# Matmuls of constants at five waits of TensorE in an eight-core transformer kernel

### What does this kernel compute?

```python
x = x + 0.5 * moe(layernorm(x))      # router of 3 layers, top 2 of 8 experts, capacity 40
x = x + window_attention(layernorm(x))
x = x + 0.5 * moe(layernorm(x))
x = x + 0.5 * quantised_ffn(layernorm(x))
x = x + resonance_attention(layernorm(x))   # tanh of cosines, gates, no softmax
x = x + 0.5 * quantised_ffn(layernorm(x))

# in moe:
h = relu(x @ rW1 + rb1)
h = relu(h @ rW2 + rb2)
scales = softmax(h @ rW3 + rb3)
topk_scales, topk_experts = top_k(scales, 2)
pos = exclusive_cumsum(one_hot(topk_experts))      # place of each token in its expert
hh = relu(dispatched @ eW1 + eb1)
out = sum(topk_scales * (hh @ eW2 + eb2)[expert, pos])
```

### What was edited?

A table says how many matmuls each of five places gets, and `idle_matmuls` picks the places: the first router2, the first stack1_t, both experts, and the last prefix and the last dispatch ahead of each experts. There, once the bank is free, TensorE multiplies the bfloat16 identity with a broadcast of bfloat16 ones, 512 columns each time, into the bank, and then waits for its data and runs the step's own matmuls, which overwrite the bank. In prefix, dispatch, experts and stack1_t the wait for the bank now comes ahead of the wait for the data. The count is 10 + 9 + 2 x (4 + 3 + 4) = 41.

```diff
+IDLE_MATMULS = {"prefix": 4, "dispatch": 3, "experts": 4, "stack1_t": 9, "router2": 10}
+
+def idle_matmuls(steps):
+
+    at, last = {}, {}
+    for step, s, n in steps:
+        if step == "experts":
+            at[(step, s, n)] = IDLE_MATMULS[step]
+            for one in ("prefix", "dispatch"):
+                at[last[one]] = IDLE_MATMULS[one]
+        elif step in ("router2", "stack1_t") and step not in last:
+            at[(step, s, n)] = IDLE_MATMULS[step]
+        last[step] = (step, s, n)
+    return at
...
+                def stay_awake(step, s, n, i):
+
+                    wait_free(pe, step, s, n, i)
+                    for _ in range(IDLE.get((step, s, n), 0)):
+                        pe.matmul(cols(step, s, n, i, 0, PSF), ident_b[:, :],
+                                  ones_b[:, None, :].to_broadcast([P, PSF // P, P]), start=True, stop=True,
+                                  skip_group_check=True)
...
                 def router2(s, n):
-                    wait_free(pe, "router2", s, n, 0)
+                    stay_awake("router2", s, n, 0)
...
                 def prefix(s, n):
+                    stay_awake("prefix", s, n, 0)
                     pe.wait_ge(chosen_ready[s], n + 1)
-                    wait_free(pe, "prefix", s, n, 0)
...
                 def dispatch(s, n):
-                    pe.wait_ge(place_ready[s], n + 1)
-                    pe.wait_ge(xn_split[s], n + 1)
                     for b in range(NB):
-                        wait_free(pe, "dispatch", s, n, b)
+                        stay_awake("dispatch", s, n, b)
+                        pe.wait_ge(place_ready[s], n + 1)
+                        pe.wait_ge(xn_split[s], n + 1)
...
                 def experts(s, n):
+                    stay_awake("experts", s, n, E // EG)
                     for one in range(STREAMS):
                         for b in range(NB):
                             wait_read(pe, "dispatch", one, n, b)
                     for i in range(E + SKEW):
                         if i < E:
-                            wait_free(pe, "experts", s, n, E // EG + i)
+                            if i:
+                                wait_free(pe, "experts", s, n, E // EG + i)
...
                 def stack1_t(s, n):
+                    stay_awake("stack1_t", s, n, 0)
                     pe.wait_ge(pads_set[s], 5)
```

More of the change, by code:

```diff
@@ L195, in macaron_kernel @@
     PLAN = bank_plan(STEPS)
+    IDLE = idle_matmuls(STEPS)
     ctx = ExitStack()
```

### What does the profiler show before the change?

How to read it: one execution, slowest core, us unless ns; L and a number is a source line. 1 busy time by engine, 2 the same in 40 slices (tenths; PEclk the granted TensorE clock), 3 DMA queues, 4 the chain that set the end, 5 groups by cost and what they waited for, 6 DMA issues and landing times.

```text
span 359.6 us, 6954 instructions; the slowest of 8 cores (354.8 to 359.6 us)
## 1 busy us (share of the span) xinstructions
PE 329.3 (92%) x2608; PEld 264.3 (73%) x2608; DVE 211.9 (59%) x633; ACT 185.1 (51%) x399; POOL 74.2 (21%) x162
## 2 busy tenths in 40 slices
PE   2499988999879999999999988999988999999996
PEld 2399977987556566666699978997877885566585
DVE  2765487358869775304376478346879721344585
ACT  2446423353683445676753432252253667999731
POOL 5110215003500000001000116201158614502000
PEclk9889999999999999999999996999989655999999
DMA  7980000000000000000000000000000000000001
GB/s 178 334 281 21 3 1 2 0 3 0 2 0 2 0 3 0 2 2 2 1 2 0 2 2 0 3 1 2 0 2 1 0 2 0 2 3 2 0 16 45
DMA packets 3216, 8.24 MB, mean 23 GB/s; under 512 B 240, under 2 KB 2416, under 8 KB 2800
## 3 DMA queue, kind: packets, MB, share of 16 engines
q1 hardware_dynamic: 3184, 7.81, 7.0%
HBM read 7.28 MB, written 0.52 MB: 22 GB/s over the span
## 4 chain that ended last, share of the span: by engine, by line
PE 73%; DVE 10%; ACT 9%; issue 3%; DMA 2%; SPq 0%; POOL 0%; ACTq 0%; DVEq 0%
PE psum L525 6%; PE psum L526 6%; PE psum L528 6%; PE psum L638 5%; PE psum L753 5%; PE psum L731 5%; PE psum L626 4%; PE psum L664 4%; PE psum L513 4%; PE psum L895 4%; PE psum L505 4%; PE psum L709 3%; PE psum L882 3%; PE psum L818 2%; DMA x<-x_dram 2%
## 5 line engine op out<-in xcount | busy, mean ns | idle before, releaser
L1204 POOL TENSOR_TENSOR rstd<-var_eps,minus_half 128x2 f32<-128x2 f32 (+1 forms) x24 | 19.2, 803 | 183.5 <-DVE var_eps L1316 183.2
L1537 DVE TENSOR_REDUCE big_r<-psum 128x4 fp32r<-128x1024 f32 x32 | 37.9, 1221 | 14.3 <-PE psum L716 14.3
L525 PE MATMUL psum<-big_r,rW_halves 128*128 128x256 f32 x128 | 38.2, 299 | 4.9 <-DVE big_r L1358 4.9
L526 PE MATMUL psum<-big_r,rW_halves 128*128 128x256 f32 x128 | 36.8, 288 | 0.0
L528 PE MATMUL psum<-big_r,rW_halves 128*128 128x256 f32 x128 | 36.8, 288 | 0.0
L525 PEld LDWEIGHTS psum<-big_r,rW_halves 128*128 128x128 f32 x128 | 25.1, 196 | 5.4 <-DVE rW_halves L1373 4.9
L709 PE MATMUL psum<-kT_r,qT_r 128*128 128x512 f32 x64 | 22.8, 438 | 3.0 <-ACT kT_r L1128 1.0
L526 PEld LDWEIGHTS psum<-big_r,rW_halves 128*128 128x128 f32 x128 | 25.2, 197 | 0.0
L528 PEld LDWEIGHTS psum<-big_r,rW_halves 128*128 128x128 f32 x128 | 25.2, 197 | 0.0
L731 PE MATMUL psum<-qT_r,kT_r 128*128 128x256 f32 x128 | 23.0, 302 | 0.0
L1062 ACT ACTIVATE hid<-psum 128x1024 f32<-128x1024 f32 x16 | 16.4, 1026 | 12.7 <-PE psum L753 11.4
(11 more groups left out here) (211 smaller groups left out, 821.8 us busy)
## 6 DMA issues: line engine op xcount, KB each, us to landing
w_expert<-w_expert_dram SPq DMA_DIRECT2D x2, 2048.0 KB, 19.1
kT<-w_router_dram SPq DMA_DIRECT2D x1, 1024.0 KB, 8.3
qT<-w_quantised_dram SPq DMA_DIRECT2D x1, 576.0 KB, 22.6
w_dense<-w_dense_dram SPq DMA_DIRECT2D x1, 544.0 KB, 22.5
x<-x_dram SPq DMA_DIRECT2D x4, 128.0 KB, 9.3
out_dram<-x SPq DMA_DIRECT2D x4, 128.0 KB, 2.0
kT<-w_router_dram SPq DMA_DIRECT2D x1, 256.0 KB, 4.0
w_small<-w_small_dram SPq DMA_DIRECT2D x1, 105.5 KB, 4.1
```

The lines of the kernel that those rows point to most:

```text
L525: pe.matmul(o, weights[0], high, start=start, stop=False)
L526: pe.matmul(o, weights[1], high, start=False, stop=False)
L1204: pool.tensor_tensor(rstd[s][:, 0:rows, :], var_eps[s][:, 0:rows, :], minus_half[:, 0:rows, :], ALU.pow) \
L1537: dve.tensor_reduce(qs[s][:, t, 4 * m:4 * m + 4, USED:USED + 1], cols("row_max", s, n, 0, 0, 2 * PSF).rearrange("p (g k) -> p g k", g=KV), ...
```

### How long did it take before?

| What | Value |
|---|---|
| time, median of 3 runs | 361.62 us (361.36 to 361.96) |
| the profiled execution's own time | 361.56 us |
| its span (core 2, the slowest) | 359.6 us |
| spans of the 8 cores | 354.8 to 359.6 us |
| PE busy | 329.3 us (92%), 2608 matmuls |
| DVE, ACT, POOL busy | 211.9, 185.1, 74.2 us |
| share of PE in the chain that ended last | 73% |
| PE's granted clock by slices of 9 us: under 0.9 in | the 2nd and 3rd (0.8), the 25th (0.6, from 216 us), the 30th (0.8, from 261 us), the 32nd to 34th (0.6, 0.5, 0.5, from 279 to 306 us) |

### What did the forecast say?

TensorE was taken to set the pace, at half clock after three waits. Gains of 3 + 3 + 6.7 less 1 us made 11.7 us, about 350 us; with a third of the gain off, 353.5 us, range 346.5 to 360 us.

### What happened to the run time?

Faster: a run takes 1.4% less time than it did.

| What | Before | After |
|---|---|---|
| time, median of 10 runs each | 361.87 us (359.55 to 362.77) | 356.17 us (354.61 to 359.05) |
| ratio, 95% interval | | 0.9863 (0.9829 to 0.9896) |
| the profiled execution's own time | 361.56 us | 355.79 us |
| spans of its 8 cores | 354.8 to 359.6 us | 347.8 to 353.5 us |
| mean granted clock, by core | 0.943 to 0.962 | 0.971 to 0.995 |

The kernel became 5.7 us faster. TensorE is busy for as long as before, with 41 matmuls more: what they added, the rest of its work saved at a higher clock.

The account below looks back on a forecast made before the run.

Parts of the forecast that it names:

- the wait of 4.65 us: Core 2's wait at the first router2; the prediction read the half clock in 15 to 20 us as following it.
- The start, put at 3 us: Start of the kernel: if the clock holds, 6 us at half clock become 3, a gain of about 3 us.
- the estimated 2.2: Time in us forecast for the ten added matmuls at the first router2, at 0.22 us each, inside a 4.65 us wait.
- The second experts, put at 3 us: Second experts: if the clock holds with the added matmuls, a gain of about 3 us.
- The delay in the first round, put at 1 us: First round's eleven matmuls, where the clock did not fall: part of them is pure delay, a loss of 1 us.
- The stretch from 281 to 303 us, put at 6.7 us: Last 13 us gain near 3.7 us, capped by ScalarE; the 9 us before, also at low clock, gain 3 us.
- The full sum: All places together: 3 + 3 + 6.7 - 1 = 11.7 us gained, so about 350 us.
- a third was taken off it: Deduction from the gain for waits on VectorE and ScalarE and because one lasting fall on the slowest core is enough.
- The prediction's rival: Clock falls all the same through gaps left or tiny matmuls; fillers only delay by some 2 us, 363.6 us; slower 0.10.

### Why the prediction came out right, and what was off in its sum

**What the gain is.** The prediction said that TensorE's clock is low behind waits and that matmuls of constants in them keep it up. That is shown. With no matmul added and the waits in their new order, the cores took 357.4 us, like the 357.05 us of the kernel before on that chip, where the change has 352.3 us (median spans of the cores with a mean clock of 0.94 or more, which leaves out those held at 0.81). From 216 to 223 us the clock was 0.52 to 0.54 before on cores 1 and 2 and is 1.00 after. The main cause of the 5.7 us is this clock: 2.4 for 1.2 GHz at the start, at the second experts, and for part of the stretch from the first stack into the resonance stage.

At the start one reading was off: the wait of 4.65 us did not cost TensorE its clock. In both kernels the router's matmuls ahead of that wait already begin 0.21 us apart, which is the pace of 1.2 GHz. There the ten matmuls raised the clock; at the other places they kept it.

The Trainium skill, page "TensorE: Matmul & The Clock Gate", section "What's actually happening", has 1.2 GHz as the default state, which activity lifts. The traces agree: the ten matmuls added at the start took 3.74 us where nine at full clock took 2.10 us, and on core 2 matmuls of the router behind them begin 0.12 us apart (15.54 and 15.66 us), for 0.21 us ahead of the ten (9.78 and 9.99 us).

**The start, put at 3 us.** Without the ten at router2 alone the first experts start 2.5 us later and the cores end 2.05 us later; against the kernel before, the step after the first experts starts 1.7 us earlier (75.8 for 77.5 us). A part is lost: on core 2 the clock fell again at 16.6 us, where VectorE had made TensorE wait for 1.39 and 0.65 us. The ten took 3.74 us and not the estimated 2.2, since the clock was low when they began; the wait of 4.65 us still hid all of it, with 1.39 us of waiting left.

**The second experts, put at 3 us.** Timelines of core 1, before and after:

```profile
219.08 5.17 PE L626 MATMUL psum<-kT,w_expert 128*128 128x160 f32 x24 [0.66 <-ACT kT L992]
224.09 1.25 PE L638 MATMUL psum<-hid,w_expert 128*128 128x160 f32 x8
```

```profile
216.92 3.44 PE L654 MATMUL psum<-kT,w_expert 128*128 128x160 f32 x24
221.42 1.32 PE L666 MATMUL psum<-hid,w_expert 128*128 128x160 f32 x8 [1.06 <-DVE hid L1509]
```

The first 24 matmuls gained 1.73 us, and a new wait on VectorE took 1.06 of it back, which the prediction did not have. Against the kernel before, the lead grew here from 1.7 us (the step after the first experts) to 2.6 us (the experts' second product), by 0.9 us. Taking the eleven out in both rounds costs more: 0.9 us at the first matmul of the second experts, 2.4 us at their second product, 2.85 us at the end of a core. On two of its eight cores the clock was then low for 10 us here, longer than on all but one core of the kernel before. Why the two comparisons differ is open; the term was right by the second and too large by the first.

**The delay in the first round, put at 1 us.** It is about zero: without these eleven the kernel took 356.18 us for 356.17. The experts then start 0.6 us earlier and wait 0.91 us for VectorE, where the wait is 0.34 us with the eleven.

**The stretch from 281 to 303 us, put at 6.7 us: the term that was mis-sized.** The prediction summed it as if the clock held once the wait at stack1_t was filled. It held on 2 of 8 cores of the profile. On the other six the first stack ran at full speed (1.98 us for 16 transposes), but a wait of 0.9 us ahead of the second stack, not among the five places, was followed by 1.2 GHz until 291 to 294 us. What this costs can be read across cores: the resonance stage takes 50.9 us where the clock stays up, 54.6 to 55.0 us after a fall of some 10 us, 58.1 us after the long one of the kernel before. In the kernel before three cores had the long one and set the time; the five others had a shorter one and took 54.1 to 54.4 us. With the nine no core of the profile had the long one, which is worth 3.5 us on the cores that set the time; without the nine alone the cores took 2.95 us longer, but some of them were 1.7 us late before they came to the stack. The other 3.7 us were left, and since the slowest of eight cores counts, the two that kept their clock (347.8 and 348.5 us) gained nothing for the kernel.

The full sum was 11.7 us, and a third was taken off it for waits on the other engines and for a fall that stays (361.6 less 7.8 us is 353.8 us; the forecast said 353.5 us). The gain was half of the full sum, not two thirds. That the time fell into the range owes something to this deduction, whose size came from no row. The prediction's rival, that the clock falls all the same and the matmuls only delay by 2 us, was right for one of the places on six cores, and wrong in its price: eleven of them where the clock did not fall cost nothing.

The parts, each taken out alone, cost 2.05, 2.85 and 2.95 us, together 7.85 us, but all of them together give 4.75 us on the same measure (357.05 less 352.3 us, on two chips). Resampled by execution, the sum of the parts lies between 5.4 and 9.7 us and the whole between 3.9 and 5.2 us (95%). So they overlap, by an amount that 4 to 6 executions each do not fix; part of it can be chance, as the falls at the start, which the stack's matmuls cannot touch, were not equally many. What decides, at a given wait, whether a core loses its clock stays open: with four matmuls more at the second stack, cores with the same gap of 0.83 us went either way (349.8 and 362.6 us), one fell behind a gap of 0.41 us (363.4 us), and both that fell stayed low until about 316 us.

### What carries over to other kernels?

Look for a low granted clock in the windows, and for the wait just ahead of it; matmuls of constants into the bank that is next in line cost nothing where another engine ends the wait (eleven of them, 356.17 us for 356.18), and gain most where TensorE sets the pace (24 matmuls in 3.44 us for 5.17). Count the gain only as far as the next engine's limit, and only if the next wait is filled too: on eight cores one that falls again sets the time. Judge such a change by many executions and by the spread of the cores, since one core keeps its clock where another of the same execution loses it (23 of 96 cores ended below 351 us, the others between 351 and 358 us).

### What did the runs show of the hardware?

The granted clock of the first 15 us is not to be trusted. The windows say 1.00 for 5 to 10 us, but the router's matmuls there begin 0.21 us apart, as at 1.2 GHz (in the trace before, at 22.79 and 22.91 us, they are 0.12 us apart). Cores 3, 4, 6 and 7 of the kernel before show no low clock at the start at all, though core 3 ran 43 matmuls from 16 to 23 us, about as few as core 1 (41). The Trainium skill, page "TensorE: Matmul & The Clock Gate", section "Seeing it yourself", warns that the trace's clock events can be unreliable; this agrees.

There is a third level beside the two. In some executions cores stood at 0.81 for long, two neighbours of a die at a time in the profiles (with four matmuls more at the second stack, cores 2 and 3 for 58 us and core 4 for 92 us without a break, core 5 for up to 41 us). Core 4 of that run:

```profile
300.00:320.00 20.00, 20.00 (x198) 12.61 (x196) 7.59 (x21) 17.24 (x27) 5.48 (x17) 0.81 0.00 1
```

The same section of that page names a peak-current limit that takes a die to 13/16 of the clock, 0.81, once three of its cores run dense matmuls; the number agrees. The page has the whole die at this clock, where the trace of that run has two cores of each die at it and the other two never; the measurement counts here. No run here isolated what sets it off. On the chip of the experiments 11 of 13 executions of the kernel before had cores with a mean clock of 0.91 or less (medians 368.7 and 370.1 us), while in the four executions with all added matmuls but the first round's eleven no core's mean was under 0.966 (356.18 us); whether the added matmuls keep this level away is not shown.
